# Two of a unit's four probability blocks written by ScalarE instead of by transfers, in a two-layer attention kernel on one core

## The chip, the cores and the metric

One Trainium2 chip, one core of it, one launch. The time is that of the device for the whole program, in microseconds (us), the median of several runs. The profile comes from one more execution.

## The reference, in short

1024 samples, 32 fields each, 64 numbers per field. 20 fields are rows of a table of 12500 rows times a weight, 2 fields are weighted sums over bags of 50 table rows, 10 fields are continuous values times a row. Then two attention blocks (4 heads of 32) and a logit:

```python
y = jnp.concatenate([onehot_fields, mh_fields, ctns_fields], axis=1)   # (1024, 32, 64)
def _attn_block(y, QW, Qb, KW, Kb, VW, Vb, RW, Rb):
    Q, K, V, Res = (y @ W.T + b for each), heads of 32
    A = jax.nn.softmax(jnp.einsum('bqhd,bkhd->bhqk', Q, K), axis=-1)
    O = jnp.einsum('bhqk,bkhd->bqhd', A, V).reshape(b, f, 128)
    return jax.nn.relu(O + Res)
y = _attn_block(y, layer 1); y = _attn_block(y, layer 2)
out = jax.nn.sigmoid(y.reshape(1024, -1) @ logitW.T + logitb)
```

All is float32.

## The kernel before, in words

The samples are cut into 64 units of 16, and two units are one block (32 blocks, b = 0 to 31). Each unit passes layer 0 and layer 1 (n = 0 and n = 1 in the code), so there are 128 pairs (n, u). A block's bag sums come either from gathered rows, folded by VectorE (20 blocks), or from a product of one-hot weights with the whole table on TensorE (the 12 blocks of PRODUCT: 0, 2, 5, 8, 11, 13, 16, 19, 22, 25, 28, 31); the weights of those products are built in 96 small batches (`batch`, matmul L385, ScalarE's drain L594) that are spread over the blocks between them. From block b to b+1 the next block is a PRODUCT block 11 times and is not 20 times.

Each engine has a program of its own, written out by hand in a fixed order, and semaphores join them. Nothing is reordered: an instruction that waits holds all that stands behind it on its engine. A block's loop runs two layers in a staggered way: layer 0 of units 2b and 2b+1, layer 1 of units 2b-1 and 2b-2.

For one (n, u) the way is: projections on TensorE (L445, L452 for layer 0; L472, L478 for layer 1), drained by ScalarE; keys laid out block-diagonally by head, in layer 0 by four transfers of SyncE's queue (`spread_keys1`, L311, from kt, which ScalarE writes in L616, into k_diag1), in layer 1 by four ScalarE instructions on 32 partitions each (L637); scores on TensorE (`scores`, L492, 16 matmuls); VectorE takes the maximum and subtracts it (`shift`, L789, L793); ScalarE takes the exponential (`exponential`, L651); VectorE sums, inverts, multiplies and transposes in 32x32 squares into `turned` (`normalise`, L800 to L811). `turned` holds the probabilities of four groups of 32 partitions. The product with the values (`attend`, L513) wants them block-diagonally in `at_diag`, group j in column block j and zeros elsewhere (the zeros are written once). `spread_probs` on SyncE lays them out with four transfers of 32 partitions x 512 numbers (L320). ScalarE then adds the bias and clips (`relu`, L657).

The joints that matter below. `spread_probs` waits for the transposition and until the `attend` before it on this layer has read `at_diag[n]`; `attend` waits for all four transfers. `turned` has two buffers, so the transposition two steps later waits for the transfers that read it. TensorE's four shared banks rotate: layer 0's query projection of a block (L445 into a bank) needs the bank that ScalarE drains in L637, and `scores(0, 2b)` needs the transfers of L311.

ScalarE's order in a block, with its waits: `first_layer(b)` (keys L616, queries L622, values L628), exponential (1, 2b-2), the relus of (1, 2b-3) and (0, 2b-1), batches, exponential (0, 2b), `second_layer(2b-1)` (L637 four times, L641, L646), exponential (0, 2b+1), relu (1, 2b-2), batches, relu (0, 2b), exponential (1, 2b-1), `bags(b+1)`, `fields(b+1)` (L608, which writes the next block's input), `second_layer(2b)`, and then `first_layer(b+1)`.

TensorE's order in a block: `project1(b)`, scores (1, 2b-2), attend (1, 2b-3), attend (0, 2b-1), scores (0, 2b), batches, `project2(2b-1)`, `residual1(b)`, scores (0, 2b+1), attend (1, 2b-2), batches, scores (1, 2b-1), attend (0, 2b), `bags(b+1)`, `fields(b+1)`, `project2(2b)`.

Of the kernel before, what the change touches and what calls it, by code (L numbers as in the profile page):

```python
# [9 lines left out]
ACT = mybir.ActivationFunctionType  # L10
# [5 lines left out]
FIELDS = 32  # L16
# [21 lines left out]
GROUP = 4  # L38
# [17 lines left out]
DMA = 16  # L56
CONSTS = 5
BANKS = 4


def a_unit(u):

    return 0 <= u < UNITS


def a_block(b):

    return 0 <= b < BLOCKS
# [78 lines left out]
NTH = score_order()  # L147
# [8 lines left out]
def build(nc, a, out):  # L156
    with ExitStack() as ctx:
# [6 lines left out]
        def sem(name):  # L164
            return ctx.enter_context(nc.semaphore(name))
# [94 lines left out]
        norm_done = sem("norm_done")  # L260
        turn_done = sem("turn_done")
        at_spread = [sem(f"at_spread{n}") for n in range(2)]
        o_out = [sem(f"o_out{n}") for n in range(2)]
        relu_done = [sem(f"relu_done{n}") for n in range(2)]
        weighted_done = sem("weighted_done")
# [27 lines left out]
        @block.sync  # L293
        def _(sp):
            def load_ctns(g):
                if g >= 2:
                    sp.wait_ge(ctns_done, CTNS_BLOCKS * (g - 1))
                width = CTNS_BLOCKS * UNIT * CONT
                for h in range(2):
                    sp.dma_start(ctns_b[g % 2][half(h), :],  # L300
                                 a["ctns"][h:h + 1, g * width:(g + 1) * width].to_broadcast([HALF, width])
                                 ).then_inc(ctns_loaded[g % 2], DMA)

            def spread_keys1(b):
                if b > 0:
                    sp.wait_ge(scores_out, NTH[0, 2 * b - 1] + 1)
                sp.wait_ge(bank_drained, USE["k", 0, 2 * b + 1] + 1)
                sp.sem_inc(sp_gate, 1)
                for h in range(HEADS):
                    r = slice(h * ATT, (h + 1) * ATT)  # L310
                    sp.dma_start(k_diag1[r, h, :, :], kt1[r, :, :]).then_inc(k_spread, DMA)  # L311

            def spread_probs(n, u):
                if u > 0:
                    sp.wait_ge(o_out[n], u)
                sp.wait_ge(turn_done, NTH[n, u] + 1)
                sp.sem_inc(sp_gate, 1)
                for j in range(GROUP):
                    r = slice(j * FIELDS, (j + 1) * FIELDS)
                    sp.dma_start(at_diag[n][r, j, :], turned[NTH[n, u] % 2][r, :]).then_inc(at_spread[n], DMA)  # L320

            first = first_col(FIRST_BLOCKS)
            sp.dma_start(idx_all[:, 0:first], a["idx"][:, 0:first]).then_inc(idx_loaded[0], DMA)
            sp.dma_start(bag_idx[:, :], a["bag_idx"]).then_inc(bag_loaded, DMA)
            sp.dma_start(bag_x[:, :], a["bag_x"]).then_inc(bag_loaded, DMA)
            sp.dma_start(idx_all[:, first:], a["idx"][:, first:]).then_inc(idx_loaded[1], DMA)
            sp.dma_start(x_all[:, :], a["x"]).then_inc(x_loaded, DMA)
            for h in range(2):
                sp.dma_start(w1[half(h), :, :], a["w1"]).then_inc(layer_loaded, DMA)
            sp.dma_start(w2[:, :, :], a["w2"]).then_inc(layer_loaded, DMA)  # L330
            sp.dma_start(logit_w[:, :], a["logit_w"]).then_inc(layer_loaded, DMA)
            load_ctns(0)
            load_ctns(1)
            sp.wait_ge(diag_cleared, 4)
            for b in range(BLOCKS + 1):
                if a_block(b):
                    spread_keys1(b)
                if a_unit(2 * b - 2):
                    spread_probs(1, 2 * b - 2)
                if a_block(b):  # L340
                    spread_probs(0, 2 * b)
                    spread_probs(0, 2 * b + 1)
                if b % CTNS_BLOCKS == 0 and 2 <= b // CTNS_BLOCKS + 1 < BLOCKS // CTNS_BLOCKS:
                    load_ctns(b // CTNS_BLOCKS + 1)
                if a_unit(2 * b - 1):
                    spread_probs(1, 2 * b - 1)
            for n, part in enumerate((EARLY, LATE)):
                sp.wait_ge(answer_ready, n + 1)
                first, count, _ = part
                sp.dma_start(out[first:first + count].rearrange("(p n) -> p n", n=OUT_COLS),  # L350
                             of_part(answer, part)).then_inc(stored, DMA)
            sp.wait_ge(stored, 2 * DMA)
# [20 lines left out]
        def _(pe):  # L373
# [123 lines left out]
            def attend(n, u):  # L497
                to, values = ((ps_o1[u % 2], v1[u % 4]), (ps_o2, v2[u % 2]))[n]
                if n == 1:
                    if u > 0:  # L500
                        pe.wait_ge(relu_done[1], u)

                    pe.wait_ge(bank_drained, USE["k", 0, min(2 * ((u + 3) // 2), UNITS - 2) + 1] + 1)
                    pe.sem_inc(pe_gate, 1)
                    nc.tensor.matmul(to[:, :], w2[:, 3, :], y2[u % 2][:, :], start=True, stop=False)  # L505
                pe.wait_ge(bank_drained, USE["v", n, u] + 1)
                pe.wait_ge(at_spread[n], (u + 1) * GROUP * DMA)
                pe.sem_inc(pe_gate, 1)
                for g in range(GROUPS):
                    for h in range(HEADS):  # L510
                        r = slice(h * ATT, (h + 1) * ATT)
                        own = slice((g * HEADS + h) * FIELDS, (g * HEADS + h + 1) * FIELDS)
                        last = nc.tensor.matmul(to[r, g * GROUP_COLS:(g + 1) * GROUP_COLS],  # L513
                                                values[:, g * HD + h * ATT:g * HD + (h + 1) * ATT],
                                                at_diag[n][:, :, own],
                                                start=False, stop=g == GROUPS - 1, tile_position=(0, h * ATT))
                last.then_inc(o_out[n], 1)
# [58 lines left out]
        def _(act):  # L576
# [71 lines left out]
            def exponential(n, u):  # L648
                mine = probs[NTH[n, u] % 2]
                act.wait_ge(shift_done, NTH[n, u] + 1)  # L650
                nc.scalar.activation(mine[:, :], mine[:, :], ACT.Exp).then_inc(exp_done, 1)  # L651

            def relu(n, u):
                act.wait_ge(o_out[n], u + 1)
                if u >= 2:
                    act.wait_ge((o_out[1], logit_done)[n], u - 1)
                nc.scalar.activation((y2, z)[n][u % 2][:, :], (ps_o1[u % 2], ps_o2)[n][:, :], ACT.Relu,  # L657
                                     bias=out_bias[:, n:n + 1]).then_inc(relu_done[n], 1)
# [13 lines left out]
            for b in range(BLOCKS + 2):  # L672
                if a_block(b):
                    first_layer(b)
                if a_unit(2 * b - 2) and a_block(b):
                    exponential(1, 2 * b - 2)
                if a_unit(2 * b - 3):
                    relu(1, 2 * b - 3)
                if a_unit(2 * b - 1):
                    relu(0, 2 * b - 1)  # L680
                if b == BLOCKS:
                    exponential(1, 2 * b - 2)
                for w in FILLS.get((b, 0), ()):
                    batch(w)
                if a_block(b):
                    exponential(0, 2 * b)
                if a_unit(2 * b - 1):
                    second_layer(2 * b - 1)
                if a_block(b):
                    exponential(0, 2 * b + 1)  # L690
                if a_unit(2 * b - 2):
                    relu(1, 2 * b - 2)
                for w in FILLS.get((b, 1), ()):
                    batch(w)
                if a_block(b):
                    relu(0, 2 * b)
                if a_unit(2 * b - 1):
                    exponential(1, 2 * b - 1)
                if b + 1 in PRODUCT:
                    bags(b + 1)  # L700
                if a_block(b + 1):
                    fields(b + 1)
                if a_unit(2 * b):
                    second_layer(2 * b)
                if b == BLOCKS:
                    sigmoid_exp(0, EARLY)
            sigmoid_exp(1, LATE)
# [2 lines left out]
        def _(dve):  # L710
# [85 lines left out]
            def normalise(n, u):  # L796
# [10 lines left out]
                if k >= 2:  # L807

                    before_n, before_u = NU[k - 2]
                    dve.wait_ge(at_spread[before_n], (before_u + 1) * GROUP * DMA)  # L810
                nc.vector.transpose(turned[k % 2][:, :], mine[:, :]).then_inc(turn_done, 1)  # L811

            def logit(u):
# [138 lines left out]
```

## Time and profile before

| | |
|---|---|
| median of 3 runs | 1058.07 us (1054.21 to 1058.69) |
| the profiled execution's own time | 1053.99 us |
| its span | 1051.7 us |
| TensorE's granted clock, mean | 0.968 of full |
| matmuls on TensorE (PE) busy | 885.1 us, 84% |
| VectorE (DVE) busy | 799.3 us, 76% |
| ScalarE (ACT) busy | 606.2 us, 58% |
| GpSimd (POOL, gathers) busy | 685.2 us, 65% |
| transfers of L320 (at_diag) | 512, of 64 KB |
| transfers of L311 (k_diag1) | 128, of 128 KB |

A busy share is a mean over places with different limits. Where an engine stood idle, the profile names what ended the idle time ("<-"); "issue" is a release that the profile shows no event for. SPq is the queue of SyncE, on which the transfers of L311 and L320 are issued.

### The profile page before, as it was taken

Reading aid. Unit: us, or ns where it says so; the run is one execution under the profiler, and the core shown is the slowest. Engines: PE = TensorE matmul, PEld = TensorE weight load, DVE = VectorE, ACT = ScalarE, POOL = GpSimd, SP = SyncE. Lnnn points to the kernel's source line nnn. Section 1 sums busy time; section 2 is a strip of 40 time slices with the busy share of each in tenths; the row PEclk is TensorE's granted clock in tenths of the full one; section 3 lists DMA queues with packets and bytes.
Section 4 is the critical chain, followed back from the end, with each engine's and each line's share of the span. In section 5 each row is a group of like instructions: output and inputs, shape, how many; then the busy total and the mean of one; then the engine's idle time right before and its main releaser. Section 6 shows DMA issues by size and latency. Waiting matters only on the chain.

```text
span 1051.7 us, 35521 instructions
## 1 busy us (share of the span) xinstructions
PE 885.1 (84%) x14992; PEld 632.3 (60%) x14992; DVE 799.3 (76%) x1354; ACT 606.2 (58%) x1071; POOL 685.2 (65%) x664
## 2 busy tenths in 40 slices
PE   5579988988988889988898798879888988988974
PEld 5457655755656565766565576556656655655743
DVE  7477787788787858778768868876787888688563
ACT  2154676666565646566655646665564666666652
POOL 6777777777777757757777775777677577710000
PEclk9988999999999989999999999999999999999997
DMA  9242343435334333333335333343433334332220
GB/s 207 70 66 66 67 87 86 89 79 85 68 87 79 86 69 74 81 64 83 87 77 95 79 68 69 77 100 77 82 73 84 68 77 87 78 68 57 52 47 21
DMA packets 56323, 81.88 MB, mean 78 GB/s; under 512 B 22184, under 2 KB 22696, under 8 KB 56168
## 3 DMA queue, kind: packets, MB, share of 16 engines
q1 hardware_dynamic: 33304, 54.61, 18.1%
q0 software_dynamic: 21120, 21.67, 17.0%
q10 hardware_dynamic: 1744, 3.35, 1.0%
q8 instruction: 120, 1.97, 0.8%
q14 instruction: 35, 0.29, 0.1%
HBM read 29.21 MB, written 0.00 MB: 28 GB/s over the span
## 4 chain that ended last, share of the span: by engine, by line
PE 37%; DVE 28%; DMA 11%; issue 10%; SPq 8%; ACT 5%; ACTq 1%
DMA k_diag<-kt 8%; PE bank L399 7%; PE ps_s L492 7%; SPq L311 5%; PE bank L472 5%; PE bank L385 5%; PE ps_o L513 4%; DVE probs L804 4%; DVE row_sum L800 3%; DVE row_max L789 3%; SPq L320 3%; DVE turned L811 2%; DMA table<-in_table 2%; DVE rows L756 2%; PE bank L478 2%
## 5 line engine op out<-in xcount | busy, mean ns | idle before, releaser
L367 POOL DMA_INDIRECT rows<-in_xx,idx_all x660 | 685.0, 1038 | 239.7 <-issue 198.1
L789 DVE TENSOR_REDUCE row_max<-ps_s 128x16 f32<-128x512 f32 x128 | 86.9, 679 | 187.8 <-PE ps_s L492 179.2
L492 PE MATMUL ps_s<-k_diag,qt 128*32 128x128 f32 x4096 | 142.7, 281 | 44.4 <-DMA k_diag<-kt 44.3
L637 ACT ACTIVATE k_diag<-bank,bias 32x512 f32<-32x512 f32 x256 | 172.9, 676 | 11.4 <-PE bank L472 9.0
L651 ACT ACTIVATE probs<-probs 128x512 f32<-128x512 f32 x128 | 80.7, 630 | 168.8 <-DVE probs L793 152.1
L513 PE MATMUL ps_o<-at_diag,v 128*32 128x128 f32 x4096 | 136.2, 280 | 43.2 <-issue 43.0
L513 PEld LDWEIGHTS ps_o<-at_diag,v 128*32 128x32 f32 x4096 | 112.1, 112 | 96.4 <-issue 96.2
L492 PEld LDWEIGHTS ps_s<-k_diag,qt 128*32 128x32 f32 x4096 | 109.4, 112 | 82.3 <-issue 75.9
L594 ACT ACTIVATE weight<-bank 128x392 f32<-128x392 f32 x192 | 83.6, 496 | 103.8 <-PE bank L385 94.7
L472 PE MATMUL bank<-y,w 128*128 128x512 f32 x256 | 130.4, 633 | 0.9 <-ACT y L657 0.9
L385 PE MATMUL bank<-chunk_hot,place_hot 64*128 64x98 f32 x1536 | 115.1, 302 | 14.8 <-DVE chunk_hot L747 9.3
L385 PEld LDWEIGHTS bank<-chunk_hot,place_hot 64*128 64x128 f32 x1536 | 103.7, 210 | 28.3 <-issue 28.3
L800 DVE TENSOR_REDUCE row_sum<-probs 128x16 f32<-128x512 f32 x128 | 87.0, 680 | 26.2 <-ACT probs L651 24.8
L811 DVE STREAM_TRANSPOSE turned<-probs 128x512 f32<-128x512 f32 x128 | 91.1, 711 | 4.4
L804 DVE TENSOR_TENSOR probs<-probs,row_inv 128x512 f32<-128x512 f32 x128 | 88.7, 693 | 4.4
L793 DVE TENSOR_TENSOR probs<-ps_s,row_max 128x512 f32<-128x512 f32 x128 | 88.5, 692 | 4.4
L478 PEld LDWEIGHTS bank<-w,y 128*128 128x128 f32 x512 | 67.6, 192 | 31.7 <-issue 31.7
L399 PE MATMUL bank<-weight,table 128*64 128x64 f32 x2352 | 73.0, 225 | 7.6 <-DMA table<-in_table 7.2
L399 PEld LDWEIGHTS bank<-weight,table 128*64 128x64 f32 x2352 | 71.3, 140 | 10.1 <-issue 10.0
L505 PE MATMUL ps_o<-y,w 128*128 128x512 f32 x128 | 72.3, 647 | 0.0
L478 PE MATMUL bank<-w,y 128*128 128x128 f32 x512 | 67.6, 275 | 0.0
L657 ACT ACTIVATE y<-ps_o,out_bias 128x512 f32<-128x512 f32 x64 | 44.2, 691 | 40.1 <-PE ps_o L513 39.2
(64 smaller groups left out, 1039.9 us busy)
## 6 DMA issues: line engine op xcount, KB each, us to landing
at_diag<-turned SPq DMA_DIRECT2D x512, 64.0 KB
k_diag<-kt SPq DMA_DIRECT2D x128, 128.0 KB
rows<-in_xx,idx_all POOLq DMA_INDIRECT x660
table<-in_table ACTq DMA_DIRECT2D x7, 448.0 KB, 14.9
ctns_b<-in_ctns SPq DMA_DIRECT2D x16, 160.0 KB
x_all<-in_x SPq DMA_DIRECT2D x1, 330.0 KB, 6.0
idx_all<-in_idx SPq DMA_DIRECT2D x1, 310.0 KB, 5.1
w<-in_w SPq DMA_DIRECT2D x2, 128.0 KB, 5.5
```

Source lines behind the costliest of these rows:

```text
L367: pool.indirect_dma_start(rows[b % ROW_BUFS][:, t, :], None, a["xx"], bass.IndirectOffsetOnAxis(ap=idx_all[:, at:at + 1].bitcast(U32), axi ...
L385: done = nc.tensor.matmul(bank(("w", w, h))[:, j * CHUNKS:(j + 1) * CHUNKS], place_hot[w % 2][half(h), j, :], chunk_hot[w % 2][half(h), j, :],
L399: last = nc.tensor.matmul(bank(("bags", b))[half(h), 0:BAGS], table[:, c, :], weight[:, c, :], start=c < 2, stop=c >= CHUNKS - 2, tile_pos ...
L472: nc.tensor.matmul(bank((m, 1, u))[:, :], w2[:, i, :], y[:, :], start=True, stop=True).then_inc(bank_filled, 1)
L478: last = nc.tensor.matmul(bank(("v", 1, u))[:, c], y[:, c], w2[:, 2, :], start=True, stop=True)
L492: last = nc.tensor.matmul(ps_s[j * FIELDS:(j + 1) * FIELDS, g * HD:(g + 1) * HD], queries[:, own], keys[:, :, own], start=True, stop=True, ...
L513: last = nc.tensor.matmul(to[r, g * GROUP_COLS:(g + 1) * GROUP_COLS], values[:, g * HD + h * ATT:g * HD + (h + 1) * ATT], at_diag[n][:, :, ...
L637: last = nc.scalar.activation(k_diag2[r, h, :], bank(("k", 1, u))[r, :], ACT.Identity, bias=bias[r, 5:6])
L789: nc.vector.tensor_reduce(row_max[k % 2][:, :], by_key(ps_s), AX.X, ALU.max).then_inc(max_done, 1)
L800: nc.vector.tensor_reduce(row_sum[k % 2][:, :], by_key(mine), AX.X, ALU.add).then_inc(sum_done, 1)
L804: nc.vector.tensor_tensor(by_key(mine), by_key(mine), over_keys(row_inv[k % 2]), ALU.mult).then_inc(norm_done, 1)
L811: nc.vector.transpose(turned[k % 2][:, :], mine[:, :]).then_inc(turn_done, 1)
```

## The change

`at_diag`'s column blocks 0 and 1 are still written by transfers, and column blocks 2 and 3 by two ScalarE copies per (n, u), of 32 partitions x 512 numbers each. `attend` on TensorE and the reuse of `turned` on VectorE wait for both kinds. The new function is called at four places of ScalarE's order.

```diff
+BY_DMA = (0, 1)
+BY_ACT = (2, 3)
@@ SyncE, spread_probs
-                for j in range(GROUP):
+                for j in BY_DMA:
@@ TensorE, attend
-                pe.wait_ge(at_spread[n], (u + 1) * GROUP * DMA)
+                pe.wait_ge(at_spread[n], (u + 1) * len(BY_DMA) * DMA)
+                pe.wait_ge(at_copied[n], u + 1)
@@ ScalarE
+            def copy_probs(n, u):
+                if u > 0:
+                    act.wait_ge(o_out[n], u)
+                act.wait_ge(turn_done, NTH[n, u] + 1)
+                for j in BY_ACT:
+                    r = slice(j * FIELDS, (j + 1) * FIELDS)
+                    last = nc.scalar.activation(at_diag[n][r, j, :], turned[NTH[n, u] % 2][r, :], ACT.Copy)
+                last.then_inc(at_copied[n], 1)
@@ ScalarE, the loop over blocks
                 for w in FILLS.get((b, 0), ()):
                     batch(w)
+                if a_unit(2 * b - 2):
+                    copy_probs(1, 2 * b - 2)
                 if a_block(b):
                     exponential(0, 2 * b)
                 if a_unit(2 * b - 1):
                     second_layer(2 * b - 1)
                 if a_block(b):
+                    copy_probs(0, 2 * b)
                     exponential(0, 2 * b + 1)
...
                 if a_block(b + 1):
                     fields(b + 1)
+                if a_block(b):
+                    copy_probs(0, 2 * b + 1)
                 if a_unit(2 * b):
                     second_layer(2 * b)
+                if a_unit(2 * b - 1):
+                    copy_probs(1, 2 * b - 1)
@@ VectorE, normalise
-                    dve.wait_ge(at_spread[before_n], (before_u + 1) * GROUP * DMA)
+                    dve.wait_ge(at_spread[before_n], (before_u + 1) * len(BY_DMA) * DMA)
+                    dve.wait_ge(at_copied[before_n], before_u + 1)
```

## Rows read from the trace of the kernel before

**Rows 1.** The page, the chain that ended last: share of the span by line
```profile
DMA k_diag<-kt 8%; PE bank L399 7%; PE ps_s L492 7%; SPq L311 5%; PE bank L472 5%; PE bank L385 5%; PE ps_o L513 4%; DVE probs L804 4%; DVE row_sum L800 3%; DVE row_max L789 3%; SPq L320 3%; DVE turned L811 2%; DMA table<-in_table 2%; DVE rows L756 2%; PE bank L478 2%
```

**Rows 2.** Waits, whole span: waiter <- releaser: us in total, times, longest
```profile
PE ps_s L492 <- DMA k_diag<-kt: 44.3, 28, 4.9
PE ps_o L513 <- issue: 43.0, 29, 4.9
...
PE bank L445 <- ACT k_diag L637: 27.5, 19, 1.5
```

**Rows 3.** Timeline, 484 to 515: start, us, engine, line, tiles, count [idle before <-releaser]
```profile
484.30 1.08 PE L492 MATMUL ps_s<-k_diag,qt 128*32 128x128 f32 x32 [0.47 <-DMA k_diag<-kt]
...
486.52 0.89 ACT L594 ACTIVATE weight<-bank 128x392 f32<-128x392 f32 x2 [1.95 <-PE bank L385]
...
487.29 0.63 ACT L651 ACTIVATE probs<-probs 128x512 f32<-128x512 f32 x1
...
488.18 0.68 DVE L800 TENSOR_REDUCE row_sum<-probs 128x16 f32<-128x512 f32 x1
...
500.67 7.39 SPq L320 DMA_DIRECT2D at_diag<-turned  x8
...
501.92 0.63 ACT L651 ACTIVATE probs<-probs 128x512 f32<-128x512 f32 x1 [3.54 <-DVE probs L793]
...
502.46 0.45 ACT L608 ACTIVATE y<-bank 128x352 f32<-128x352 f32 x1
...
502.80 2.74 ACT L637 ACTIVATE k_diag<-bank,bias 32x512 f32<-32x512 f32 x4
...
506.62 1.27 ACT L616 ACTIVATE kt<-ps_o,bias 128x512 f32<-128x512 f32 x2
...
508.18 3.58 SPq L311 DMA_DIRECT2D k_diag<-kt  x4
...
511.03 2.01 PE L513 MATMUL ps_o<-at_diag,v 128*32 128x128 f32 x64 [0.93 <-issue]
...
514.53 1.08 PE L492 MATMUL ps_s<-k_diag,qt 128*32 128x128 f32 x32 [1.50 <-DMA k_diag<-kt]
```

**Rows 4.** Timeline, 533 to 546, the next block being one of PRODUCT
```profile
533.36 0.47 ACT L608 ACTIVATE y<-bank 128x352 f32<-128x352 f32 x1 [0.49 <-PE bank L419]
...
534.41 2.75 ACT L637 ACTIVATE k_diag<-bank,bias 32x512 f32<-32x512 f32 x4 [0.59 <-PE bank L472]
...
538.25 1.27 ACT L616 ACTIVATE kt<-ps_o,bias 128x512 f32<-128x512 f32 x2
...
539.60 3.56 SPq L311 DMA_DIRECT2D k_diag<-kt  x4
...
545.25 1.08 PE L492 MATMUL ps_s<-k_diag,qt 128*32 128x128 f32 x32 [1.63 <-DMA k_diag<-kt]
```

**Rows 5.** Groups by line and shape: busy us, mean ns of one, idle before
```profile
L637 ACT ACTIVATE k_diag<-bank,bias 32x512 f32<-32x512 f32 x256 | 172.9, 676 | 11.4 <-PE bank L472 9.0
...
L651 ACT ACTIVATE probs<-probs 128x512 f32<-128x512 f32 x128 | 80.7, 630 | 168.8 <-DVE probs L793 152.1
...
L628 ACT ACTIVATE v<-bank 128x512 f32<-128x512 f32 x64 | 35.6, 631 | 0.9 <-issue 0.6 <-PE bank L452 0.2
```

**Rows 6.** Timeline of TensorE: three of its waits, at 388, 573 and near the end
```profile
388.58 1.94 PE L492 MATMUL ps_s<-k_diag,qt 128*32 128x128 f32 x32 [3.20 <-DMA k_diag<-kt]
...
573.06 1.96 PE L513 MATMUL ps_o<-at_diag,v 128*32 128x128 f32 x64 [2.87 <-issue]
...
1032.28 1.53 PE L513 MATMUL ps_o<-at_diag,v 128*32 128x128 f32 x32 [4.88 <-issue]
```

**Rows 7.** The chain in order of time, 390 to 425: start, us, what
```profile
390.52 3.72 PE bank L385 x32
...
423.17 1.96 PE bank L385 x32
```

**Rows 8.** Windows, 390 to 395: busy of each engine, granted clock, transfers
```profile
390.00:395.00 5.00, 5.00 (x45) 4.06 (x38) 2.67 (x4) 1.62 (x4) 3.78 (x5) 0.50 0.22 60
```

More of the change, by code:

```diff
@@ L262, in build @@
         at_spread = [sem(f"at_spread{n}") for n in range(2)]
+        at_copied = [sem(f"at_copied{n}") for n in range(2)]
         o_out = [sem(f"o_out{n}") for n in range(2)]
```

## The prediction, made before the changed kernel had run

> **What bounds the kernel now.** I read the chain first: it isn't owned by one engine. Its largest piece is the wait for the key transfers of L311 (8%), another 5% is their issue on SyncE, and TensorE and VectorE lines follow; L320, the transfers that the change thins out, has 3% [rows 1]. The waits say the same from TensorE's side: 44.3 us for k_diag in 28 waits and 43.0 us at L513, where only the transfers of at_diag can be what it waits for, in 29; and 27.5 us, 19 times, at the query projection of layer 0, which waits for ScalarE's L637 [rows 2]. So ScalarE, busy 58% of the span, is late in at least 19 of the 31 steps from a block to the next.
>
> The timeline shows why. I take a step from the start S of one scores(0, 2b) to that of the next. For a next block that isn't of PRODUCT (20 steps) it is 484.30 to 514.53, 30.23 us [rows 3]. After S, TensorE runs its list nearly full, but the end of the step is set elsewhere: VectorE works without a gap until its shift of (1, 2b-1), for which ScalarE had waited 3.54 us at 501.92. From there ScalarE runs without a hole: exponential, y at 502.46, four k_diag from 502.80, queries, values, kt at 506.62 to 507.89. The transfers are issued from 508.18 and scores(0, 2b) starts at 514.53, 6.35 us after the first issue, having waited 1.50 us. Everything TensorE does between (L513 at 511.03) has slack before that. For a next block of PRODUCT (11 steps), TensorE's table product sets the time up to y (533.36); then ScalarE idles 0.59 us for k_diag, and kt (538.25), transfers (539.60) and scores (545.25, 5.65 us after the issue) follow [rows 4]. In both, the stretch from y to the key transfers is ScalarE's alone, and its length goes whole into the period.
>
> **The price of a copy.** The trace has no copy from SBUF on 32 partitions. Neighbours, each 512 numbers long: L628, a copy from PSUM on 128 partitions, takes 35.6 us of busy time for 64, 0.556 each; L651, SBUF to SBUF, 80.7/128 = 0.630; L637, which has a bias and 32 partitions, 172.9/256 = 0.675 [rows 5]. I take 0.60, between the first two, which share its function and its memories: 1.2 us per pair of copies, ends 1.11 and 1.35. Below nothing it can't be, as an engine in order only gains work. For 128 pairs that is 154 us of ScalarE, 606 to 760, 72% of the span: by shares alone it would fit. L637 with 32 partitions (676 ns) costs what L651 with 128 does (630 ns) [rows 5], so a quarter of the rows saves nothing. The Trainium skill, "ScalarE: Activation LUTs", section "What ACT_TABLE_LOAD costs", says that an ACTIVATE takes one element per cycle and lane, 186 ns + 0.833 ns per element with immediate operands, and that neighbours overlap by 93 ns. By it a pair would be 612 + 519 = 1.13 us, and the sum below some 6 us less. That rule speaks against the change: work is paid by length and not by how few partitions it has.
>
> **The change, part by part.** Four pairs per block.
>
> (a) copy(1, 2b-2), after the batch, ahead of exponential (0, 2b). The batch L594 ends at 487.41 and the exponential follows without a gap (487.29, overlapping); `turned` was ready, but the order forbids the copy any sooner. The exponential moves by 1.2. VectorE started the row sum at 488.18, 0.26 after the exponential ended (487.92) [rows 3]. So VectorE, which sets the 20 steps, moves by 1.2 - 0.26, about 1.0. In the 11 PRODUCT steps VectorE has slack; only scores (1, 2b-1), which waits for the previous shift, feels it, an estimated 0.3 on TensorE.
>
> (b) copy(0, 2b), after second_layer, ahead of exponential (0, 2b+1). In the row's step ScalarE idles here for VectorE's shift, so the copy costs nothing. If that cover were gone it would be another 1.2 per step. Behind it stand the relus and batches; attend (0, 2b) needs the copy, but gets its transfers at about the same time.
>
> (c) copy(0, 2b+1), between y and k_diag, and (d) copy(1, 2b-1), between the values of second_layer and kt. Their data are ready. In the 20 steps there is no hole: +1.2 and +1.2. In the 11 steps 0.59 of idle time (less the 0.3 by which it moves) absorbs part: from S, kt comes 0.9 + 1.2 = 2.1 late. Behind both wait k_diag, kt, L311's transfers, scores(0, 2b) and all of the next step.
>
> (e) Removed: half of L320's 512 issues and bytes. L320 held SyncE from 500.67 to 508.06, past the end of kt at 507.89 [rows 3]: 0.2 goes. With a gap ahead of them, the key transfers should land as in the PRODUCT step, 5.65 after the issue where it was 6.35: I take 0.75 for the 20 steps with its spread, 0.1 for the 11; the ends are 0 and 1.2. The wait at L513 (0.93 at 511.03) lies ahead of the scores' wait for k_diag and gives nothing. I count about five steps in which L513 was the last, as at 573.06 with 2.87 [rows 6]: there the step already held some slack for kt, so I take 1 us off each. The wait at L513 inside the PRODUCT steps: two transfers less bring it forward by two issues, (a) puts it back by as much; zero. At the end of the program the chain is serial (4.88 at 1032.28 [rows 6]) and ScalarE has nothing to do: two issues less in each of three waits, -4 in all.
>
> (f) VectorE's and TensorE's added waits are for copies that end before the transfers' landing or well before use; nothing of mine.
>
> (g) The clock. After a wait of TensorE the granted clock fell in places: 390 to 395 has 0.50, the 1.2 GHz level, and there the batch took 3.72 where it takes 1.96; the scores just ahead took 1.94 where they take 1.08 [rows 3, 6 to 8]. TensorE's wait before S grows from about 1.5 to 3 or 4 us, so such places should become more frequent. I take nine more at an average of 1.3 on the path, +12; ends 0 and 40.
>
> **The sum.** 20 x (1.0 + 2.4 - 0.75 - 0.2) = 49; 11 x (2.1 - 0.1) = 22; L513 steps -5; end -4; clock +12. Together +74 on the profiled execution's 1054.0, 1128. That execution ran 4.1 under the median of the runs shown (1058.07), so the forecast is 1132 us. Low end of the terms: copies 1.11, (a) absorbed, relief 1.2 and no clock loss: 20 x 0.8 + 11 x 1.6 - 9 = 25, 1083. High end: 1.35, no relief: 20 x 3.85 + 11 x 2.5 + 40 = 145, 1203.
>
> **Rivals.**
> *The clock falls in every step.* For it: the scores at 388.58 waited 3.20 and then took 1.94, and mine would wait as long each time. Against: 2.87 at 573.06 left the product behind it at full speed (1.96 for 64) [rows 6]. Price: 0.86 on scores and up to 1.76 on a batch, some 2.0 a step on the path instead of my 12: 1120 + 62 = 1182. The Trainium skill, "TensorE: Matmul & The Clock Gate", section "HAM oscillation", tells of a loop whose wait for data brought the lowered clock back in every pass; by it this rival would hold, while the rows bear out only some of the waits. Chance 0.12.
>
> *The copies become the product's releaser.* copy(0, 2b) ends an estimated 1 us before attend (0, 2b); where VectorE or a second batch makes it later, TensorE stands at L513 for ScalarE, about 1 us in each step: 1132 + 30 = 1162. Against: the margin in the rows. Chance 0.05.
>
> *Half is hidden.* The transfers' relief is at its high end and (a) vanishes in VectorE's slack: about 1.2 a step, 1095. For it: SyncE's issue and both transfers are 16% of the chain [rows 1]. Against: the key transfers alone took 5.65 in the quiet step too. Chance 0.15.
>
> *Not slower.* One mechanism: the shared transfer queue between kt and scores is the limiter and not ScalarE. All 43.0 us at L513 goes (1.4 a step), and 1.3 of the key transfers and 0.3 of the issue with it, while (a) is hidden: 2.4 - 3.0 = -0.6 a step, 1058 - 19 = 1039. It decides once the relief at L311's landing passes what (c) and (d) add ahead of it. Against: L513's waits lie mostly before a later wait of the same queue, and the gap in ScalarE between y and kt doesn't exist. Chance 0.08.
>
> That leaves 0.60 for the forecast. A measurement of this kernel tells about 0.5% from no change. The last rival's mass is half inside that bound: faster 0.04, same 0.04, slower 0.92. The range leaves out the last rival and the upper tail of the clock: 1086 to 1182; the likeliest case's own is 1100 to 1160.
>
> **What would show it.** (c), (d): two ScalarE copies of about 0.6 each between y and k_diag and two more before kt, without idle time; S to S longer by 2.5 (20 steps) and 2 (11). (a): ScalarE's exponential (0, 2b) with VectorE's row sum now waiting for it. (b): an idle time still ahead of exponential (0, 2b+1). (e): L311's first issue right after kt, landing some 5.6 later. (g): more scores groups of 1.9. TensorE's waits: k_diag L637 from 1.50 to 2.7 a time, and k_diag<-kt from 1.5 to about 3. I am wrong if kt isn't later against S, or if the key transfers land in under 4 us.

## The result, and the profile after

The changed kernel takes 1163.86 us (median of 4, 1155.28 to 1169.80), the kernel before 1058.38 beside it on the same chip: 1.0995 of it, with a 95% interval of 1.091 to 1.108. The profiled execution took 1167.35 us, its span is 1164.5. The forecast was 1132, the range 1086 to 1182; the likeliest case's own range ended at 1160. So direction and mechanism came as forecast, and the size lay 32 us above the forecast, 4 us beyond the end of that case. Every ratio in this document leaves out the slow runs, those more than 1.5% above the fastest of their kernel, so it can differ a little from the ratio of the two medians printed beside it.

The page of the changed kernel (busy time, chain by engine and by line, four groups):

```profile
PE 945.7 (81%) x14992; PEld 675.5 (58%) x14992; DVE 801.5 (69%) x1354; ACT 773.6 (66%) x1327; POOL 672.9 (58%) x664
...
PE 35%; DVE 19%; ACT 17%; issue 12%; DMA 11%; SPq 4%; ACTq 1%
DMA k_diag<-kt 9%; PE ps_s L496 7%; PE bank L389 6%; PE bank L403 6%; ACT k_diag L642 5%; ACT at_diag L664 5%; SPq L315 4%; PE ps_o L518 3%; ACT kt L621 3%; PE bank L476 3%; DVE row_max L810 2%; DVE probs L825 2%; DVE row_sum L821 2%; DMA table<-in_table 2%; PE bank L449 2%
...
L664 ACT ACTIVATE at_diag<-turned 32x512 f32<-32x512 f32 x256 | 160.2, 626 | 14.1 <-DVE turned L833 9.6
...
L621 ACT ACTIVATE kt<-ps_o,bias 128x512 f32<-128x512 f32 x64 | 40.5, 684 | 2.1 <-PE ps_o L449 1.4
...
L518 PE MATMUL ps_o<-at_diag,v 128*32 128x128 f32 x4096 | 135.0, 278 | 12.1 <-ACT at_diag L664 5.8 <-DMA at_diag<-turned 5.8 <-issue 0.4
...
L821 DVE TENSOR_REDUCE row_sum<-probs 128x16 f32<-128x512 f32 x128 | 87.2, 681 | 79.4 <-ACT probs L656 76.9
```

and, of the kernel before, its chain by engine:

```profile
PE 37%; DVE 28%; DMA 11%; issue 10%; SPq 8%; ACT 5%; ACTq 1%
```

ScalarE's busy time grew by 167 us, of which the copies are 160, and it is still only 66%. But its share of the chain went from 5% to 17%, and three of its lines are now among the larger ones, the copy (L664) with them, where [rows 1] shows none. TensorE's busy time grew by 61 us with the same instructions: it ran more of them at the lower clock (mean granted clock 0.910, before 0.968).

TensorE's waits in the changed kernel (releaser: us in total, times, longest):

```profile
PE bank L449 <- ACT k_diag L642: 65.6, 31, 2.9
PE ps_s L496 <- DMA k_diag<-kt: 63.9, 28, 4.8
...
PE ps_o L518 <- ACT at_diag L664: 5.8, 1, 5.8
```

The query projection now waits for k_diag in all 31 steps, 65.6 us, where it was 27.5 in 19; the waits for the key transfers went from 44.3 to 63.9 [rows 2]. The 43.0 us at the product with at_diag shrank to 12.1 (L518 of the page above), but the waits at the other two places grew by more. For a copy the product waited once, 5.8 us, at 1133.64 in the program's end and in none of the 31 steps.

A step of the changed kernel whose next block isn't one of PRODUCT, 537.18 to 571.21, the counterpart of [rows 3] (timeline: start, us, engine, line):

```profile
537.18 1.08 PE L496 MATMUL ps_s<-k_diag,qt 128*32 128x128 f32 x32 [1.23 <-DMA k_diag<-kt]
...
540.31 1.26 ACT L664 ACTIVATE at_diag<-turned 32x512 f32<-32x512 f32 x2
...
541.60 0.63 ACT L656 ACTIVATE probs<-probs 128x512 f32<-128x512 f32 x1
...
542.26 0.69 DVE L821 TENSOR_REDUCE row_sum<-probs 128x16 f32<-128x512 f32 x1 [1.21 <-ACT probs L656]
...
546.10 1.26 ACT L664 ACTIVATE at_diag<-turned 32x512 f32<-32x512 f32 x2
...
549.22 0.63 ACT L656 ACTIVATE probs<-probs 128x512 f32<-128x512 f32 x1 [1.86 <-DVE probs L814]
...
556.62 0.45 ACT L613 ACTIVATE y<-bank 128x352 f32<-128x352 f32 x1
...
557.09 1.26 ACT L664 ACTIVATE at_diag<-turned 32x512 f32<-32x512 f32 x2
...
558.38 2.76 ACT L642 ACTIVATE k_diag<-bank,bias 32x512 f32<-32x512 f32 x4
...
561.28 2.08 PE L449 MATMUL bank<-y,w 64*128 64x512 f32 x4 [2.94 <-ACT k_diag L642]
...
561.75 0.59 ACT L651 ACTIVATE v<-bank 128x512 f32<-128x512 f32 x1
...
562.36 1.26 ACT L664 ACTIVATE at_diag<-turned 32x512 f32<-32x512 f32 x2
...
563.65 1.27 ACT L621 ACTIVATE kt<-ps_o,bias 128x512 f32<-128x512 f32 x2
...
564.99 2.41 SPq L315 DMA_DIRECT2D k_diag<-kt  x4
...
571.21 1.08 PE L496 MATMUL ps_s<-k_diag,qt 128*32 128x128 f32 x32 [1.47 <-DMA k_diag<-kt]
```

Read it from S (537.18). The first copy pair stands ahead of the exponential, and VectorE's row sum waits 1.21 us for it: 5.08 after S instead of 3.88 [rows 3]. The second pair (546.10) costs nothing: the exponential at 549.22 still had to wait 1.86 for VectorE. From y to the end of kt (564.92) ScalarE works without a hole, with two copy pairs in it: 8.30 us where it was 5.43. Then the transfers, issued at once.

The same four pieces for all 31 steps, from the starts and ends in each kernel's timeline (means in us; "other" are the 20 steps to a block outside PRODUCT, "PRODUCT" the 11 to one in it):

| piece | other: before, after | PRODUCT: before, after |
|---|---|---|
| S to y | 18.01, 19.89 | 20.19, 21.02 |
| y to the end of kt | 5.47, 8.22 | 6.16, 8.31 |
| end of kt to the first issue | 0.32, 0.08 | 0.08, 0.08 |
| first issue to the next S | 6.05, 5.67 | 5.78, 5.64 |
| the step | 29.85, 33.86 | 32.21, 35.05 |

20 x 4.01 + 11 x 2.84 = 111.4, and head and end of the program +1.4: 112.8, the difference of the spans. S to y isn't uniform. There are three kinds of step: the 11 that follow a PRODUCT block, the 9 between two others, and the 11 to a PRODUCT block. I took the second lowest value of each kind as its quiet level: 17.33, 18.08 and 18.87 before, 18.70, 19.37 and 19.18 after. Before, 8 of the 31 steps lie more than 0.8 us above their level, after, 16, by up to 5 us. What lies above the levels, "the excess" from here on, adds up to 21.4 us before and 38.1 after. At the start of such a step one sees this (changed kernel: first its timeline, the scores at S after a long wait; then the window 1014 to 1020 with the busy time of PE, PEld, DVE, ACT and POOL, the granted clock, the transfers' share and GB/s):

```profile
1014.78 1.93 PE L496 MATMUL ps_s<-k_diag,qt 128*32 128x128 f32 x32 [3.32 <-DMA k_diag<-kt]
1016.65 3.74 PE L389 MATMUL bank<-chunk_hot,place_hot 64*128 64x98 f32 x32
```

```profile
1014.00:1020.00 6.00, 5.22 (x64) 4.86 (x64) 2.67 (x4) 0.89 (x2) 0.05 (x1) 0.50 0.41 36
```

Scores 1.93 instead of 1.08 and a batch 3.74 instead of 1.96 [rows 7], at a granted clock of 0.50 (1.2 GHz), right behind a wait of 3.32 us.

### The profile page after: what moved, and what is told of

It is laid out like the page before. It is cut to its first block, busy times and chain, and to the rows that moved or that the text cites. A ratio compares the mean times of both kernels' runs of the same rounds, so it can differ in the third digit from the quotient of the medians.

```text
span 1164.5 us, 35775 instructions
## 1 busy us (share of the span) xinstructions
PE 945.7 (81%) x14992; PEld 675.5 (58%) x14992; DVE 801.5 (69%) x1354; ACT 773.6 (66%) x1327; POOL 672.9 (58%) x664
## 4 chain that ended last, share of the span: by engine, by line
PE 35%; DVE 19%; ACT 17%; issue 12%; DMA 11%; SPq 4%; ACTq 1%
DMA k_diag<-kt 9%; PE ps_s L496 7%; PE bank L389 6%; PE bank L403 6%; ACT k_diag L642 5%; ACT at_diag L664 5%; SPq L315 4%; PE ps_o L518 3%; ACT kt L621 3%; PE bank L476 3%; DVE row_max L810 2%; DVE probs L825 2%; DVE row_sum L821 2%; DMA table<-in_table 2%; PE bank L449 2%
## 5 line engine op out<-in xcount | busy, mean ns | idle before, releaser
L371 POOL DMA_INDIRECT rows<-in_xx,idx_all x660 | 672.7, 1019 | 340.9 <-issue 196.6
L496 PE MATMUL ps_s<-k_diag,qt 128*32 128x128 f32 x4096 | 156.0, 298 | 69.1 <-DMA k_diag<-kt 63.9
L496 PEld LDWEIGHTS ps_s<-k_diag,qt 128*32 128x32 f32 x4096 | 118.4, 119 | 111.5 <-issue 107.7
L664 ACT ACTIVATE at_diag<-turned 32x512 f32<-32x512 f32 x256 | 160.2, 626 | 14.1 <-DVE turned L833 9.6
L518 PEld LDWEIGHTS ps_o<-at_diag,v 128*32 128x32 f32 x4096 | 111.8, 111 | 62.3 <-issue 62.1
L389 PE MATMUL bank<-chunk_hot,place_hot 64*128 64x98 f32 x1536 | 128.7, 322 | 20.8 <-issue 9.5
L518 PE MATMUL ps_o<-at_diag,v 128*32 128x128 f32 x4096 | 135.0, 278 | 12.1 <-ACT at_diag L664 5.8
L476 PE MATMUL bank<-y,w 128*128 128x512 f32 x256 | 142.0, 682 | 0.9 <-ACT y L671 0.9
L389 PEld LDWEIGHTS bank<-chunk_hot,place_hot 64*128 64x128 f32 x1536 | 115.8, 228 | 38.2 <-issue 38.2
L449 PE MATMUL bank<-y,w 64*128 64x512 f32 x128 | 48.4, 831 | 65.6 <-ACT k_diag L642 65.6
L482 PEld LDWEIGHTS bank<-w,y 128*128 128x128 f32 x512 | 70.4, 199 | 34.5 <-issue 34.5
```

Source lines behind the costliest of these rows:

```text
L371: pool.indirect_dma_start(rows[b % ROW_BUFS][:, t, :], None, a["xx"], bass.IndirectOffsetOnAxis(ap=idx_all[:, at:at + 1].bitcast(U32), axi ...
L389: done = nc.tensor.matmul(bank(("w", w, h))[:, j * CHUNKS:(j + 1) * CHUNKS], place_hot[w % 2][half(h), j, :], chunk_hot[w % 2][half(h), j, :],
L476: nc.tensor.matmul(bank((m, 1, u))[:, :], w2[:, i, :], y[:, :], start=True, stop=True).then_inc(bank_filled, 1)
L496: last = nc.tensor.matmul(ps_s[j * FIELDS:(j + 1) * FIELDS, g * HD:(g + 1) * HD], queries[:, own], keys[:, :, own], start=True, stop=True, ...
L664: last = nc.scalar.activation(at_diag[n][r, j, :], turned[NTH[n, u] % 2][r, :], ACT.Copy)
```

## The experiments

My theory after the result: the loss is the place of three of the four copy pairs in ScalarE's order, plus some lowered clock that the longer waits of TensorE bring. The rivals: ScalarE's added work as such; the clock as a main part; the product's wait for the copies.

**The relief alone.** ScalarE's copies left out.

```diff
-                    copy_probs(0, 2 * b)
...
-                pe.wait_ge(at_copied[n], u + 1)
```

> The changed kernel with ScalarE's copies and the waits for them left out, so column blocks 2 and 3 of at_diag stay zero: the relief of the halved transfers alone. If the copies and what they bring about are the whole loss, and the relief is what the step table of the changed kernel shows (issue of L311 0.2 us sooner after kt, landing 0.1 to 0.4 sooner), this runs 10 to 25 us under the kernel before, 1033 to 1048. If the transfers had been a true limiter (the rival that forecast no loss), it runs 40 us or more under it.

Measured: 1034.06 us, 0.9652 of before (0.959 to 0.971; the kernel before took 1071.98 beside it). The absolute time lies where expected, but the gain, 38 us, is more than twice the 10 to 25. Its trace against that of before gives only 1051.7 - 1032.5 = 19 us, so the rest lies in the runs of this occasion, on which the kernel before was slower. The transfers' relief is real, 2 to 3.5%, and smaller than what the copies took. By the ratio it is close to the 40 us that I had set for a true limiter, by the traces it is half of that; which is nearer isn't settled. In the trace 11 of the 19 us come from key transfers that are issued and land sooner (0.24 and 0.31 us in each of the 20 steps), most of the rest from a shorter S to y in the PRODUCT steps, which isn't the same in every trace of one kernel.

**The copies alone.** All four transfers, and the copies into a tile that nobody reads.

```diff
-BY_DMA = (0, 1)
+BY_DMA = (0, 1, 2, 3)
...
-                    last = nc.scalar.activation(at_diag[n][r, j, :], turned[NTH[n, u] % 2][r, :], ACT.Copy)
+                    last = nc.scalar.activation(spare[n][r, :], turned[NTH[n, u] % 2][r, :], ACT.Copy)
...
-                pe.wait_ge(at_copied[n], u + 1)
```

> The kernel before with all four transfers, and ScalarE's copies at the places of the change, but written to a spare tile that nobody reads; VectorE's reuse of turned waits for them too. The price of the copies without relief. If ScalarE's order is the cause: as slow as the changed kernel or up to 25 us slower, 1160 to 1190. If the wait of the product for the copies (L518 <- ACT) were the cause, it would be near the kernel before, under 1100.

Measured: 1188.98 us, 1.1105 (1.106 to 1.115). The copies' price without the relief is 11%. TensorE doesn't wait for copies here and still the kernel is no faster. That alone doesn't clear the product's wait, since this run lacks the relief of 2 to 3.5% as well; what clears it is the changed kernel's trace, with its single such wait of 5.8 us outside the steps. y to kt is 8.22 again.

**One place filled.** Four idle matmuls ahead of the query projection.

```diff
                     if m == "q":
+                        if b > 0:
+                            pe.wait_ge(shift_done, NTH[1, 2 * b - 2])
+                            pe.sem_inc(pe_gate, 1)
+                            for _ in range(4):
+                                nc.tensor.matmul(ps_s[:, :], w2[:, 3, :], y2[0][:, :], start=True, stop=True)
```

> The changed kernel plus four idle matmuls per block (128x512, into ps_s after the shift before has read it) in TensorE's wait for k_diag ahead of layer 0's query projection, 2.9 us long; their result is overwritten. They keep TensorE busy there. If the lowered clock is a third of the loss (my reading: 212 us at 1.2 GHz against 69 before), the granted clock comes back from 0.91 to about 0.96 and the time to 1125 to 1145. If the clock costs little because TensorE then waits anyway, the clock rises and the time stays within 1155 to 1170.

Measured: 1177.78 us, 1.0983 (1.092 to 1.105), the changed kernel's ratio; the clock rose to 0.945. My first reading, that the lowered clock was a third of the loss, missed. In the trace the wait at the query projection is gone, and the wait ahead of S grew instead (in the 20 steps from a mean of 1.51 us to 2.91): what a higher clock saves at this place, TensorE waits afterwards for the key transfers. The filling isn't free either: first issue to S is 5.98 and 6.36 (PRODUCT) instead of 5.67 and 5.64. The excess stayed at 37.6 us, with the wait ahead of S still there.

**Three pairs moved.** The same copies at other places; only ScalarE's order differs.

```diff
                 if a_block(b):
                     exponential(0, 2 * b)
+                if a_unit(2 * b - 2):
+                    copy_probs(1, 2 * b - 2)
...
+                if a_block(b):
+                    copy_probs(0, 2 * b + 1)
                 if a_unit(2 * b - 1):
                     exponential(1, 2 * b - 1)
...
@@ first_layer, between the keys (kt) and the queries
+                if a_unit(2 * b - 3):
+                    copy_probs(1, 2 * b - 3)
...
```

The calls at the three old places are taken out.

> The change with three of its four pairs of copies at other places of ScalarE's order: (1, 2b-2) behind exponential (0, 2b), (0, 2b+1) ahead of exponential (1, 2b-1), where ScalarE waits for VectorE, and (1, 2b-1) in the next first_layer between keys and queries. The same work on every engine. If the place and not the amount is the cause: y to the end of kt is 5.5 to 6.2 us again, the clock is near 0.97, and the time is within 20 us of the kernel before, 1040 to 1070. If ScalarE's added 160 us as such are the cause, it stays above 1120.

Measured: 1046.11 us, 0.9743 (0.971 to 0.978). A loss of 10% (1.0983 with the filling on this same occasion) became a gain, with the same work on every engine. The moved copies are still not free: beside it the kernel without them took 1034.06. The clock came back to 0.951 and not to the 0.97 that I had expected. The timeline of ScalarE in it:

```profile
509.68 1.26 ACT L666 ACTIVATE at_diag<-turned 32x512 f32<-32x512 f32 x2 [2.29 <-DVE turned L835]
510.97 0.63 ACT L658 ACTIVATE probs<-probs 128x512 f32<-128x512 f32 x1
511.51 0.45 ACT L613 ACTIVATE y<-bank 128x352 f32<-128x352 f32 x1
511.85 2.74 ACT L644 ACTIVATE k_diag<-bank,bias 32x512 f32<-32x512 f32 x4
514.62 0.69 ACT L648 ACTIVATE qt<-bank,bias 128x512 f32<-128x512 f32 x1
515.20 0.59 ACT L653 ACTIVATE v<-bank 128x512 f32<-128x512 f32 x1
515.68 1.27 ACT L621 ACTIVATE kt<-ps_o,bias 128x512 f32<-128x512 f32 x2
516.97 1.26 ACT L666 ACTIVATE at_diag<-turned 32x512 f32<-32x512 f32 x2
```

The pair ahead of the exponential runs while VectorE makes the maximum and the subtraction for which that exponential waits (it waited 3.54 there in [rows 3]); the exponential follows it without a gap. y to kt is the old chain again, 5.45, and the pair behind kt is off it.

**The two parts of the move, each alone.** First only the pairs between y and kt moved, then only the pair ahead of exponential (0, 2b).

> The change with only the two pairs that stood between y and kt put elsewhere ((0, 2b+1) ahead of exponential (1, 2b-1), (1, 2b-1) behind the keys of the next first_layer); copy(1, 2b-2) stays ahead of exponential (0, 2b). By the step tables these two pairs cost 20 x 2.75 + 11 x 2.15 = 79 of the 105 us, so this should run 70 to 90 us under the changed kernel, 1.01 to 1.03 of the kernel before, with y to kt back at 5.5 and 6.2 us and S to y still 1 to 1.9 us longer than before. If the clock were a separate part of the loss, S to y would shrink too as the clock recovers.

Measured: 1073.04 us, 1.0187 (1.011 to 1.027), some 85 us under the changed kernel by the ratios. y to kt is 5.45, S to y 19.63 with quiet levels of 18.76 and 19.42, as in the changed kernel. The excess fell from 38.1 to 24.1 us, so with these two pairs went some slow steps as well. How many is uncertain: two traces of one kernel, the version with three pairs moved, have an excess of 27.4 and of 17.5 us.

> The change with only copy(1, 2b-2) moved, behind exponential (0, 2b). The two pairs between y and kt stay. If the pair ahead of the exponential is what lengthens S to y by 1.9 us, S to y returns to 18.0 to 18.5 us in the 20 steps while y to kt stays 8.2, and the time is 1.06 to 1.075 of the kernel before. If the lowered clock lengthens S to y, it stays near 19.5 and the time above 1.085, since the waits that lower the clock are still there.

Measured: 1130.75 us, 1.0734 (1.060 to 1.087). S to y fell to 18.29, with quiet levels of 17.28 and 18.07 again, though the clock stood at 0.928 and the excess at 29.8 us. So the two pairs between y and kt make 8% and the one ahead of the exponential some 3%, and the quiet levels follow that pair and not the clock.

**Keys drained earlier.** kt right behind the four k_diag, ahead of layer 1's queries and values; once on top of the moved pairs, once on the kernel before. The keys have a semaphore of their own for it (the diff shows the move alone).

```diff
                 last.then_inc(bank_drained, 1)
+                if u % 2 == 0 and a_block(u // 2 + 1):
+                    first_keys(u // 2 + 1)
                 act.wait_ge(bank_filled, USE["q", 1, u] + 1)
...
```

> The version with three pairs moved, and besides ScalarE drains layer 0's keys (kt) right behind the four k_diag of second_layer, ahead of its queries and values; the keys get a semaphore of their own for it. If the stretch from y to kt is what sets the period in every step, it shrinks by about 1.2 us (queries and values, 0.59 + 0.47 from start to start, and some overlap), and the time by 25 to 35 us against the moved version, 0.94 to 0.955 of the kernel before. If TensorE's own list or its queries become the bound at once, the gain is under 10 us.

Measured: 1055.41 us beside 1054.09. One run took 1034.70, the other nine 1050.74 to 1060.61: undecided, and the expected 0.94 to 0.955 (991 to 1007 us) was reached by none.

> The kernel before, all four transfers, with only the keys drained early as in the other run. The same shortening of y to kt, so 25 to 35 us under the kernel before if nothing else binds. But kt then ends before SyncE has issued the transfers of at_diag (L320 held it past kt already), so part of the gain should be lost in SyncE's queue: 10 to 25 us under, 0.975 to 0.99. If it gains as much as the version with copies does on top of its own, SyncE's queue is no limit there.

Measured: 1055.38 us, 1.0023 (0.998 to 1.007): no change. Both missed, and their traces show where the microsecond went (that of the first is of an execution of 1057.51 us at a clock of 0.937, not of the run of 1034.70). I take the 20 steps. On the kernel before, y to kt shrank from 5.47 to 4.42, but the end of kt to the first issue grew from 0.32 to 1.33, as SyncE was still issuing at_diag's transfers, and the first issue to S from 6.05 to 6.35. With the copies SyncE is free (0.09), but the first issue to S grew to 7.82: there TensorE no longer waits for the keys. It has a new wait earlier in its list, for the bank of layer 1's values, which now drain behind kt (waits of the moved version with early keys, and then of the kernel before with them):

```profile
PE bank L457 <- ACT v L658: 37.2, 31, 1.7
```

```profile
PE bank L453 <- ACT v L651: 35.4, 29, 1.3
```

**Both waits filled.** Three more idle matmuls just ahead of scores(0, 2b) of the changed kernel, and two at each place of the moved version.

```diff
+                if n == 0 and u % 2 == 0 and u > 0:
+                    pe.wait_ge(shift_done, NTH[n, u])
+                    pe.sem_inc(pe_gate, 1)
+                    for _ in range(3):
+                        nc.tensor.matmul(ps_s[:, :], w2[:, 3, :], y2[0][:, :], start=True, stop=True)
                 if n == 0:
                     pe.wait_ge(k_spread, (u // 2 + 1) * HEADS * DMA)
```

> The changed kernel with idle matmuls in both of TensorE's long waits of a step: four of 128x512 ahead of layer 0's query projection (as in the run filled at that place alone) and three more in the wait for the key transfers, just ahead of scores(0, 2b). The step table splits S to y into a quiet level and steps that lie 1.5 to 2.7 us over it, in which the scores at S ran at 1.2 GHz; above the quiet level they add up to 38 us in the changed kernel, 21 in the kernel before. If TensorE's wait ahead of S is what brings the low clock behind S, these steps go: granted clock 0.97 or more, 15 to 30 us under the changed kernel (1.07 to 1.085 of before). If the filling itself delays the scores or the excess has another cause, it stays at 1.095 or above.

Measured: 1174.59 us, 1.1176 (1.111 to 1.124), at a clock of 0.983. The excess fell from 38.1 to 10.0 us, with the levels unchanged (18.71, 19.37, 19.18). So most of the excess is the low clock's, and the wait ahead of S brings it; what the last 10 us are stays open. The time didn't follow, as the two fillings delay S. First issue to S rose from 5.67 to 6.39, and in PRODUCT steps from 5.64 to 7.67, together 37 us (its timeline of TensorE, the filling and the scores behind it):

```profile
534.76 2.84 PE L496 MATMUL ps_s<-y,w 128*128 128x512 f32 x6
537.53 1.08 PE L506 MATMUL ps_s<-k_diag,qt 128*32 128x128 f32 x32
```

> The version with three pairs moved, with two idle matmuls at each of the two places. Its steps add up to 27 us above the quiet level. If the low clock is what they are made of: 10 to 20 us under the moved version, 0.955 to 0.967 of the kernel before. If the waits are too short for the filling (1.3 to 1.75 us ahead of S, against 1.1 us of filling), it gains nothing: 0.97 to 0.98.

Measured: 1059.17 us, 1.0055 (1.002 to 1.010), 1.6% slower than the moved version beside it. Again the excess fell (from 17.5 us in the moved version's trace of the same occasion to 10.3), and more than that came back as delay: first issue to S grew from 5.53 to 6.24, and in the PRODUCT steps from 5.85 to 7.25, 30 us together. Missed.

> The moved version once more, with more rounds and beside the filled ones on one chip: 0.965 to 0.985 of the kernel before. It tells whether a version with the copies beats the kernel before on a second occasion, and what the filled one is to be compared with.

Measured: 1039.62 us, 0.9897 (0.986 to 0.994), beside 1055.54. On two occasions the moved version is faster than the kernel before, by 2.6% and by 1.0%; both intervals exclude no change, and they don't overlap. How large the gain is thus depends on the occasion. It is the version that beats both kernels.

## Why the prediction was right, and where its terms were off

Direction and mechanism were right, the size was not: three loss terms were too small and two reliefs too large. The forecast column is the recorded sum, the measured one is made of the pieces of the step table.

| term | forecast | measured |
|---|---|---|
| (c), (d): pairs between y and kt | 20 x 2.4 + 11 x 1.8 = 68 | 20 x 2.75 + 11 x 2.15 = 79 |
| (a): pair ahead of exponential (0, 2b) | 20 + 3 = 23 | 30 (quiet levels: 11 x 1.37 + 9 x 1.29 + 11 x 0.31) |
| (g): the clock, taken as the growth of the excess | 12 | 38.1 - 21.4 = 17 |
| (e): SyncE free sooner | -4 | -5 |
| (e): key transfers land sooner | -16 | 20 x -0.38 + 11 x -0.14 = -9 |
| (e): steps that L513 set; the end | -5, -4 | +1 (head and end; of the steps nothing apart) |
| sum | +74 | +113 |

The mechanism held: ScalarE's stretch from y to kt is in the period whole, and undoing its two pairs gave back 85 us, 79 of it by the table and the rest mostly by fewer slow steps. (b) held: the exponential behind that pair kept 1.86 us of idle time in the row's step and at least 0.23 in every one. TensorE's waits came smaller than the 2.7 and 3 us a time that I had named as signs, 2.1 at the query projection and 2.3 ahead of S. The errors all but one point the same way and add up to 39 us. The range held them because its upper end came from a rival, the clock, that didn't come true; by its own terms the forecast was short:

- **The copy's price.** I took 1.2 for a pair, 0.60 for each copy; a pair costs 1.42. A copy takes 0.626 (L664 above), and the rest is the overlap with its neighbours. In the kernel before, kt started 0.47 after the start of the values, though these last 0.59 (its row, with kt at 506.62 in [rows 3]):

```profile
506.15 0.59 ACT L646 ACTIVATE v<-bank 128x512 f32<-128x512 f32 x1
```

In the changed kernel the copies start 0.61 after the values (561.75, 562.36) and kt another 1.29 later (563.65): 0.61 + 1.29 - 0.47 = 1.43. Putting the pair there adds its own 1.26 and takes away an overlap of 0.11. That could have been read beforehand: the four k_diag on 32 partitions take 2.74 [rows 3], no less than four times their mean of 0.676 [rows 5], so they don't overlap, and they are the copies' nearest relatives. My 0.556 came from L628, whose mean is 0.631 and whose busy time is short by its overlaps [rows 5]. The estimate by the Trainium skill's "ScalarE: Activation LUTs" ("What ACT_TABLE_LOAD costs"), 0.612 per copy, was close for one; its overlap of 93 ns this case's trace shows between neighbours on 128 partitions (some 0.10) and not for these copies.
- **(a).** The exponential began 4.42 after S instead of 2.99 (541.60, 487.29), later by the same 1.43. The row sum came 1.20 later: of the 0.26 us of slack all but 0.03 was taken, as forecast. y came 1.28 later in this step, and the quiet levels of the 20 steps rose by 1.29 to 1.37. So this term too is short by the price of the pair, and a further 0.1 that isn't explained.
- **The relief of the key transfers.** I compared two single steps, 6.35 and 5.65. The means of all steps were 6.05 and 5.78, and a quiet queue brought 5.67. The step that I had picked as typical was a slow one: a term times 20 deserves the mean of 20.
- **The end and L513.** Nine microseconds booked from two rows; nothing of it appeared. Head and end together took 1.4 us more, and at the end stood the one wait for a copy (5.8 us).
- **The clock.** 17 for 12, good for a guess with ends of 0 and 40, and partly luck: I took nine more places at 1.3 each, and there are eight more slow steps at about 2. The 17 comes from one trace of each kernel and is uncertain by several us, as two traces of the moved version differ by 10 in their excess. The rival in which it falls in every step didn't come true: 16 of 31 steps lie over 0.8 us above the quiet level, against 8. What "TensorE: Matmul & The Clock Gate" of the Trainium skill ("HAM oscillation") tells of a wait in each pass is seen here in about half of the passes. The runs added what I didn't have: at the query projection what the lower clock costs is taken from a later wait, behind S it is not, and buying it off with idle matmuls cost more than it gave.

The rival with the copies as releaser of the product (1162) lies nearest to the measured 1164, and is still wrong: TensorE waited for a copy at L518 once, 5.8 us, and in none of the steps in which the rival wanted about 1 us. "Half is hidden" (1095) is out as well: (a) came in full, and the key transfers gave 9 us. The rival "not slower" assumed that the shared transfer queue sets the step. The relief alone is worth 2 to 3.5%, so it isn't nothing; but it stood against 11% of added chain. With the copies in other places a gain of 1.0 to 2.6% remained. That this is the relief less a rest of the copies' cost fits the sizes; no run shows it apart.

## What to carry to other kernels

An engine at 58% has room, but not everywhere: before giving it work, look for the stretch in which it runs without a hole between a product and the transfer that the next product waits for, and put nothing there if its data allow another place. The good place for the added work is right ahead of an instruction that waits for another engine, once its own data are ready. And a saved microsecond on such a chain is only a gain as far as the next wait: the early keys lost most of theirs once to SyncE's queue and once to a bank.

## What the runs showed of the hardware that I had not expected

- Two copies from SBUF to SBUF, 32 partitions x 512 numbers, took 1.26 us together, 0.626 each with no overlap; two 128-partition drains of kt from PSUM took 1.27 with 0.684 each, so these do overlap, by some 0.10. It isn't a matter of SBUF or PSUM: the four k_diag, 32 partitions each and read from PSUM, don't overlap either (2.76 for four of 0.677), while the exponential, SBUF to SBUF on 128 partitions, does overlap with what follows it (549.22 and 0.63, the next at 549.76):

```profile
549.76 0.67 ACT L671 ACTIVATE z<-ps_o,out_bias 128x512 f32<-128x512 f32 x1
```

In these kernels overlap is missing where an instruction begins at another partition than the one before it; whether that is the reason wasn't tested.
- A lower mean clock says little of the time by itself: it went from 0.910 to 0.945 at an unchanged ratio (1.0995 and 1.0983), and to 0.983 at a higher one (1.1176), in runs whose filling had a cost of its own.
- The same kernel before took 1058.38, 1071.98, 1054.09 and 1055.54 us on four occasions, a spread of 1.7%; only ratios of runs on one chip, side by side, carry a few per cent.
